# Cloned table rows made by a one-hot matmul instead of a trip through memory, and spans of 512 columns instead of 448, in the dense graph sums of a four-layer GNN

## Chip, core and metric

The kernel runs on one core of one Trainium2 chip. The metric is the device time of one launch in microseconds (us); lower is better. Before the change the median of three runs is 5094.93 us (5087.5 to 5095.85).

## What is computed

Node features x (3125 nodes, 128 features) pass through four graph layers over one list of 50000 edges (src, dst), each followed by a residual sum and a layer norm:

```
x = layernorm(x + arma(x))       # two ARMA convolutions, K=3 stacks, T=2 steps each, with batch norm
x = layernorm(x + gcn(x))        # out = segment_sum(norm * (x @ W)[src], dst) + b, self loops added
x = layernorm(x + rgcn(x))       # 9 relations, both directions, two layers
x = layernorm(x + neighbour(x))  # segment_sum(x[src], dst) @ Wn.T + bn + x @ Ws.T + bs
```

The change lies in the sums of the form `segment_sum(h[src], dst)`, where each pass sums one table h of 3125 rows of 128 values.

## The kernel before

Nodes are padded to NP = 3200 = 25 tiles of 128 (NT = 25; the last tile has LAST = 53 real nodes). `adjacency` counts the edges between every two nodes once and keeps the counts in memory as a matrix `pairs` of 3200 by 3200 fp16. A graph sum is then a dense product: `dense_stage` multiplies a table of rows by this matrix on TensorE.

A table value is fp32; it is split into PARTS = 3 bf16 parts whose sum is the value, and the three are multiplied in turn. For each tile m, TensorE makes 128 table rows in PSUM bank 7 (`table`, L1626, one or more fp32 products; absent where the rows are given), ScalarE rounds the first part (L1701), VectorE takes the rest (L1733, or L1731 without a scale), ScalarE rounds the second part (L1704), VectorE takes the third (L1736) and then increments `split`. TensorE then takes the tile: for each of three parts, seven matmuls (L1650), one per span of output columns, each accumulating in a PSUM bank of its own (banks 0 to 6). The weights of a matmul are the part (128 by 128), the moving data are the counts. The counts of a tile are one transfer on SyncE's queue (L1607) into a ring of four. In the last tile of a pass the spans are the outer loop, and after each span `summed` lets VectorE read that bank (`drain`, `finish`, L2282).

The stages and their passes (M) of 25 tiles: `sum_x` (1, rows given), `sum_arma2` (2; the trace calls it sum_arma), `sum_arma3` (3; also sum_arma), `sum_gcn` (1, with loops: three or six more short matmuls per tile against an identity, L1661), `sum_neighbour` (1, with an `own` term, L1684). That is 8 passes and 200 tiles.

**Spans.** The last span of `wide` ends at node N: six spans of 448 columns and one of 437, 3125 in all.

**Clones.** A pair count above 2048 is not exact in fp16. For such rows the padding rows of the last tile stand in: `heavy_stage` gives each a clone row, and the last tile's parts must hold in row 53 and above copies of the heavy nodes' rows. Before, GpSimd writes every tile's parts to memory after `split` (L1583, 25 writes a pass), waits for all of them, and fetches 128 rows by the list `clone_node` into the last tile's parts (L1585); TensorE waits for `fetched` ahead of the last tile.

**Order.** Each engine runs its list in order. TensorE makes tables up to AHEAD = 5 tiles ahead of the tile it sums (two at the start, then one extra per half tile until it is five ahead). The parts ring has HOLD = NT + 5 places. From the second pass on, VectorE drains the pass before right after it has split tile t = AHEAD - 2 = 3 of the new pass, and TensorE's first seven matmuls of the new pass wait for their bank's `evacuated`.

Of the kernel before, what the change touches and what calls it, by code (L numbers as in the profile page):

```python
# [16 lines left out]
P = 128  # L17
# [25 lines left out]
SPANS = -(-NP // SPAN)  # L43
WIDE = 448
BLOCKS_OF_PAIRS = NT * SPANS
# [6 lines left out]
def span(g):  # L52

    return slice(g * SPAN, min(g * SPAN + SPAN, NP))


def wide(g):

    return slice(g * WIDE, min(g * WIDE + WIDE, N))

# [1118 lines left out]
def heavy_stage(nc, k):  # L1179
# [4 lines left out]
    with Stage(nc, "heavy") as c:  # L1184
# [9 lines left out]
        found = c.sb("clone_node", [P, 2])  # L1194
        clone = c.sb("clone", [P, NT, P], BF16)
        ps = c.psum("ps", [P, 3, 512])
# [4 lines left out]
        def _(dve):  # L1201
            done = 0

            def then(inst):
# [19 lines left out]
            then(nc.vector.tensor_scalar(where[:, :], where[:, :], -1.0, None, ALU.add))  # L1224
            then(nc.vector.tensor_tensor(clone[:, :, :], k.iota[:, None, 0:P].to_broadcast([P, NT, P]),
                                         where[:, :, None].to_broadcast([P, NT, P]), ALU.is_equal))
            nc.vector.tensor_tensor(clone[0:LAST, NT - 1, :], clone[0:LAST, NT - 1, :], k.ident16[0:LAST, :],
                                    ALU.add).then_inc(cloned, 1)
# [4 lines left out]
        @block.tensor  # L1233
        def _(pe):
            pe.wait_ge(ready, 1)
            nc.tensor.matmul(ps[:, 0, 0:NT], ones[:, :], heavy16[:, :], start=True, stop=True)
            nc.tensor.matmul(ps[:, 1, 0:NT], before[:, :], heavy16[:, :], start=True, stop=True).then_inc(counted, 1)
            pe.wait_ge(cloned, 1)
            for t in range(NT):
                last = nc.tensor.matmul(ps[:, 2, 0:2], clone[:, t, :], place[:, t, :], start=(t == 0),  # L1240
                                        stop=(t == NT - 1))
            last.then_inc(placed, 1)
# [305 lines left out]
def dense_stage(nc, k, tag, pairs, passes, scale, finish, rows=None, own=None, loops=False, loads=(), beside=None):  # L1548
# [9 lines left out]
    RING = 4  # L1558
    HOLD = NT + 5
    AHEAD = 5  # L1560
    with Stage(nc, tag) as c:
# [4 lines left out]
        streamed = c.sems(*(f"streamed{j}" for j in range(RING)))  # L1566
        tabled, headed, rested, second, split, used, summed, evacuated, step, loaded = c.sems(
            "tabled", "headed", "rested", "second", "split", "used", "summed", "evacuated", "step", "loaded")
        kept, fetched = k.rows_kept, k.rows_fetched
        kept_before, fetched_before = k.rows_moved * NT, k.rows_moved  # L1570
        k.rows_moved += M
# [44 lines left out]
        def _(pe):  # L1616
# [12 lines left out]

            tables = 0  # L1630

            def tables_up_to(end):

                nonlocal tables
                while tables < min(end, TOTAL):
                    table(tables)
                    tables += 1

            tables_up_to(2)
            for n in range(TOTAL):  # L1640
                b, t = divmod(n, NT)
                pe.wait_ge(streamed[n % RING], 16 * (n // RING + 1))
                pe.wait_ge(split, n + 1)
                if t == NT - 1:
                    pe.wait_ge(fetched, 16 * (fetched_before + b + 1))

                def add(part, g, start, stop):

                    here = wide(g)
# [4 lines left out]
                def add_loops():  # L1654

                    here = slice(t * P, min(t * P + P, N))
                    edges = [here.start, *(g * WIDE for g in range(SPANS) if here.start < g * WIDE < here.stop), here.stop]
                    for part in range(PARTS):
                        for first, end in zip(edges, edges[1:]):
                            g, at = divmod(first, WIDE)  # L1660
                            last = nc.tensor.matmul(ps[:, g, at:at + end - first],  # L1661
                                                    parts[:, n % HOLD, part * P:part * P + P],
                                                    k.ident16[:, first - here.start:end - here.start],
                                                    start=False, stop=False, skip_group_check=True)
                    return last

                if t < NT - 1:
                    for part in range(PARTS):
                        for g in range(SPANS):
                            if b and t == 0 and part == 0:  # L1670
                                pe.wait_ge(evacuated, (b - 1) * SPANS + g + 1)
                            last = add(part, g, t == 0 and part == 0, False)
                        if part == 0:
                            tables_up_to(min(n + AHEAD, 2 * n + 3))
                    if loops:
                        last = add_loops()
                    last.then_inc(used, 1)
                else:
                    if loops:
                        add_loops()  # L1680
                    for g in range(SPANS):
                        here = wide(g)
                        if own is not None:
                            nc.tensor.matmul(ps[:, g, 0:here.stop - here.start], own[1], own[0][:, here],  # L1684
                                             start=False, stop=False)
                        for part in range(PARTS):
                            last = add(part, g, False, part == PARTS - 1)
                        last.then_inc(summed, 1)
                tables_up_to(min(n + 1 + AHEAD, 2 * n + 4))

        @block.scalar
        def _(act):
            for m in range(TOTAL):
# [4 lines left out]
                if m >= HOLD:  # L1698
                    wait_used(act, m - HOLD)
                    act.wait_ge(fetched, 16 * (fetched_before + (m - HOLD) // NT + 1))  # L1700
                nc.scalar.activation(here[:, 0:P], value(m), ACT.Copy,  # L1701
                                     scale=1.0 if scale is None else scale[:, t:t + 1]).then_inc(headed, 1)
                act.wait_ge(rested, m + 1)
                nc.scalar.copy(here[:, P:2 * P], rest[:, m % 2, :]).then_inc(second, 1)  # L1704

        @block.vector
        def _(dve):
# [9 lines left out]
            def drain(b):  # L1717

                for g in range(SPANS):
                    here = wide(g)  # L1720
                    dve.wait_ge(summed, b * SPANS + g + 1)
                    finish(b, here, ps[:, g, 0:here.stop - here.start], then, evacuated)

            for m in range(TOTAL):
# [7 lines left out]
                else:  # L1732
# [155 lines left out]
def setup(nc, c):  # L1888
# [15 lines left out]
    k.dinv = sb("dinv", [P, NT])  # L1904
    k.dinv_loop = sb("dinv_loop", [P, NT])
    k.clone_node = sb("clone_node", [P, 1], I32)
# [3 lines left out]
    k.rows_kept = nc.alloc_semaphore("table_rows_kept")  # L1910
    k.rows_fetched = nc.alloc_semaphore("table_rows_fetched")
    k.rows_moved = 0
    k.cloned = nc.alloc_semaphore("clone_rows_fetched")
# [361 lines left out]
def scaled(nc, k, target):  # L2275
# [3 lines left out]
    def finish(b, here, part, then, evacuated):  # L2279
        if here.stop == N:  # L2280
            nc.vector.memset(target[:, b, N:NP], 0.0)
        nc.vector.tensor_tensor(target[:, b, here], part, k.dinv_row[:, here], ALU.mult).then_inc(evacuated, 1)  # L2282
# [264 lines left out]
def gnn_kernel(nc, A, out):  # L2547
    dram = {name: nc.dram_tensor(name, (rows, width), dt, kind="Internal").ap()
            for name, rows, width, dt in (
                ("arma1", NP, K * HID, F32), ("by_src", NP, R * D, F32), ("by_dst", NP, R * D, F32),  # L2550
                ("exact", NP, NP, U16), ("rows", NP, PARTS * P, BF16), ("pairs", NP, NP, FP16))}
    with ExitStack() as c:
        k = setup(nc, c)
        k.table_rows = dram["rows"]
        with Stage(nc, "graph") as g:
# [38 lines left out]
```

## Time and profile before

| | us |
|---|---|
| median of three runs | 5094.93 |
| runs | 5087.5, 5095.85, 5094.93 |
| the profiled execution's own time | 5087.5 |
| its span, first to last instruction | 5086.2 |

The span is shorter than the own time by 1.3 us, which lie around the first and the last instruction. The profile page and the trace are of that one execution. TensorE has two rows there: PE is the matmuls, PEld the weight loads, which overlap with them. Matmuls are pipelined, so the duration of one is longer than the distance to the next; the distance is what counts in a stream.

### The profile page before, as it was taken

How to read it: one execution, taken by the hardware profiler on the slowest of the kernel's cores; microseconds unless marked ns; L12 is line 12 of the kernel's file. 1: busy time of each engine (PE TensorE's matmuls, PEld its weight loads, DVE VectorE, ACT ScalarE, POOL GpSimd, SP SyncE). 2: the span in 40 equal slices, each digit the busy share in tenths (PEclk: the TensorE clock that was granted, in tenths of full speed). 3: DMA queues.
4: the chain of work that ended last, by engine and by line, in shares of the span. 5: the costliest groups of instructions: out<-in, count | busy, mean ns of one | idle time of the engine just before them, and what ended most of it. 6: DMA issues, size and time to landing. Idle time of an engine off the chain costs nothing. (4 is left out here: it accounts for less than half of the span.)

```text
span 5086.2 us, 60811 instructions
## 1 busy us (share of the span) xinstructions
PE 3733.6 (73%) x16870; PEld 2409.4 (47%) x16871; DVE 2487.1 (49%) x3877; ACT 966.3 (19%) x2688; POOL 2036.5 (40%) x2254
## 2 busy tenths in 40 slices
PE   5977856598999959999988677676667544444459
PEld 2544522256555525555554465565555433433345
DVE  7989977505888871112325644344436522222221
ACT  2937746423000031111221000000001000000011
POOL 0000000102777701011000577777772777777731
PEclk7978979899999979999988855555558755555569
DMA  0000023525888807356344422222225322222215
GB/s 18 0 0 0 0 91 142 211 91 185 295 294 292 296 24 237 124 191 223 132 149 154 169 52 53 53 53 53 53 53 191 124 53 53 53 53 52 53 55 166
DMA packets 162006, 576.87 MB, mean 113 GB/s; under 512 B 44321, under 2 KB 56194, under 8 KB 161613
## 3 DMA queue, kind: packets, MB, share of 16 engines
q0 software_dynamic: 97200, 308.78, 19.8%
q1 hardware_dynamic: 64278, 265.76, 14.7%
q8 instruction: 73, 1.20, 0.1%
q14 instruction: 65, 0.52, 0.0%
q10 hardware_dynamic: 390, 0.60, 0.0%
HBM read 443.46 MB, written 131.51 MB: 113 GB/s over the span
## 5 line engine op out<-in xcount | busy, mean ns | idle before, releaser
L2140 PE MATMUL ps_sum_rgcn<-gathered_rgcn,select_sum_rgcn 128*128 x3328 | 998.9, 449 | 683.0 <-DMA gathered_rgcn<-by_dst,row 370.9
L2140 PEld LDWEIGHTS ps_sum_rgcn<-gathered_rgcn,select_sum_rgcn 128*128 128x128 f32 x3328 | 779.1, 314 | 759.2 <-issue 754.6
L2055 POOL DMA_INDIRECT gathered_rgcn<-by_dst,row x782 | 741.5, 948 | 238.2 <-issue 230.9
L2055 POOL DMA_INDIRECT gathered_rgcn<-by_src,row x686 | 647.6, 944 | 245.3 <-issue 200.4
L718 PE MATMUL ps_sum_arma<-gathered_sum_arma,select_sum_arma 128*128 128x384 f32 x1664 | 551.0, 491 | 19.3 <-DMA gathered_sum_arma<-arma,other 16.2
L704 POOL DMA_INDIRECT gathered_sum_arma<-arma,other x416 | 393.7, 946 | 377.9 <-POOLq L790 211.4
L1650 PE MATMUL ps_sum_arma<-pair_counts_sum_arma,parts_sum_arma 128*128 128x448 f16 x2625 | 519.4, 354 | 5.1 <-DMA pair_counts_sum_arma<-pairs 5.1
L2209 DVE TENSOR_TENSOR select_sum_rgcn<-one_hot_sum_rgcn,ps_coef_sum_rgcn 128x2048 f32<-128x2048 bf16 x52 | 119.0, 2288 | 680.6 <-PE ps_sum_rgcn L2140 680.5
L718 PEld LDWEIGHTS ps_sum_arma<-gathered_sum_arma,select_sum_arma 128*128 128x128 f32 x1664 | 308.2, 190 | 262.0 <-issue 65.5
L752 DVE TENSOR_TENSOR acc_arma_end<-acc_arma_end,ps_sum_arma 128x768 f32 x416 | 396.8, 954 | 55.6 <-PE ps_sum_arma L718 34.3
L2173 ACT COPY sums_sum_rgcn<-ps_sum_rgcn 128x128 f32<-128x128 f32 x100 | 26.6, 266 | 1868.3 <-PE ps_sum_rgcn L2140 1868.3
L1650 PEld LDWEIGHTS ps_sum_arma<-pair_counts_sum_arma,parts_sum_arma 128*128 128x128 bf16 x2625 | 257.8, 98 | 226.1 <-DMA pair_counts_sum_arma<-pairs 5.6
L2064 PE MATMUL ps_turn_sum_rgcn<-ident,one_hot_sum_rgcn 128*128 128x128 bf16 x832 | 245.8, 303 | 150.5 <-issue 106.7
L489 PE MATMUL ps_sort<-chunk_one_hot_sort,high_one_hot_sort 128*128 128x416 f16 (+1 forms) x816 | 284.4, 349 | 57.2 <-DVE group_one_hot_sort L447 57.2
L2186 DVE COPY turned_sum_rgcn<-ps_turn_sum_rgcn 128x1024 bf16<-128x1024 bf16 x104 | 71.6, 689 | 504.7 <-PE ps_got_sum_rgcn L2071 473.1
L474 ACT ACTIVATE low_one_hot_sort<-place_one_hot_sort,low_in_sort 128x128 f16<-128x128 f16 (+1 forms) x816 | 299.0, 425 | 94.1 <-DVE place_one_hot_sort L447 93.9
L1583 POOL DMA_DIRECT2D rows<-parts_sum_arma x125 | 67.7, 542 | 569.0 <-DVE parts_sum_arma L1736 561.2
L493 PE MATMUL ps_sort<-chunk_one_hot_sort,low_one_hot_sort 128*128 128x416 f16 (+1 forms) x816 | 282.9, 347 | 0.0
L1733 DVE SCALAR_TENSOR_TENSOR rest_sum_arma<-ps_sum_arma,dinv,parts_sum_arma 128x128 f32<-128x128 f32 x125 | 43.8, 350 | 435.0 <-ACT parts_sum_arma L1701 435.0
L1457 PE MATMUL ps_pairs<-target_one_hot_pairs,source_one_hot_pairs 128*128 128x512 f16 x576 | 167.9, 433 | 106.4 <-ACT ps_pairs L1469 37.8
L2181 DVE TENSOR_TENSOR one_hot_sum_rgcn<-local,ps_iota_sum_rgcn 128x2048 bf16<-128x2048 f32 x104 | 237.4, 2283 | 7.8 <-DVE select_sum_rgcn L2209 2.5
L495 PE MATMUL ps_sort<-group_one_hot_sort,local_one_hot_sort 128*128 128x225 f16 (+1 forms) x816 | 215.6, 264 | 0.0
(444 smaller groups left out, 5202.1 us busy)
## 6 DMA issues: line engine op xcount, KB each, us to landing
pair_counts_sum_arma<-pairs SPq DMA_DIRECT2D x125, 800.0 KB, 4.4
by_src<-rows_rgcn_src_table SPq DMA_DIRECT2D x50, 576.0 KB, 2.8
by_dst<-rows_rgcn_dst_table SPq DMA_DIRECT2D x50, 576.0 KB, 3.8
exact<-whole_pairs SPq DMA_DIRECT2D x25, 800.0 KB, 3.4
pairs<-whole_pairs POOLq DMA_DIRECT2D x25, 800.0 KB, 5.1
pair_counts_sum_x<-pairs SPq DMA_DIRECT2D x25, 800.0 KB, 4.4
pair_counts_sum_gcn<-pairs SPq DMA_DIRECT2D x25, 800.0 KB, 4.3
air_counts_sum_neighbour<-pairs SPq DMA_DIRECT2D x25, 800.0 KB, 4.3
```

What stands on the lines that cost most here:

```text
L474: nc.scalar.activation(self.low[e, parity, u // 2, :, u % 2], place, ACT.Copy, scale=o.low_in[e, bass.ds(i * U + u, 1)]).then_inc(self.wei ...
L489: nc.tensor.matmul(self.ps[:, 0, 0:C], self.high[e, parity, pair, :, at], chunk, start=False, stop=False)
L493: nc.tensor.matmul(self.ps[:, 1, 0:C], self.low[e, parity, pair, :, at], chunk, start=False, stop=False)
L495: nc.tensor.matmul(self.ps[:, 2, 0:self.G], self.local[e, parity, pair, :, at], self.group[e, parity, pair, :, at], start=False, stop=Fals ...
L704: nc.gpsimd.indirect_dma_start(got[:, n % PLACES, :], None, table, bass.IndirectOffsetOnAxis(ap=rows[:, n:n + 1], axis=0)).then_inc(arrive ...
L718: last = nc.tensor.matmul(ps[:, (u % RING) * BANKS + b, 0:W], select[:, u, :], got[:, u % PLACES, b * W:b * W + W], start=True, stop=True)
L752: nc.vector.tensor_tensor(row.rearrange("p a (b w) -> p (a b) w", w=W), row.rearrange("p a (b w) -> p (a b) w", w=W), part, ALU.add).then_ ...
L1650: return nc.tensor.matmul(ps[:, g, 0:here.stop - here.start], parts[:, n % HOLD, part * P:part * P + P], count[:, n % RING, here], start=s ...
L2055: nc.gpsimd.indirect_dma_start(got[:, n % PLACES, :], None, table, bass.IndirectOffsetOnAxis(ap=o.row[:, n % C:n % C + 1], axis=0)).then_i ...
L2064: inst = nc.tensor.transpose(ps_turn[:, half, v, :], hot[:, parity, half * OCTET + v, :], k.ident16[:, :])
L2140: nc.tensor.matmul(ps[:, bass.ds(slot, P)], select[:, parity, u, :], rows[:, bass.ds(place, D)], start=False, stop=False, skip_group_check ...
L2181: nc.vector.tensor_tensor(hot[:, parity, :, :], k.local[:, bass.ds(first, U), None].to_broadcast([P, U, P]), ps_iota[:, None, 0:P].to_broa ...
```

## The change

The clone rows are made on TensorE. A one-hot matrix `clone` (25 tiles of 128 by 128 bf16, with the identity for the 53 real rows of the last tile), so far a temporary of `heavy_stage`, is kept for the whole kernel. In each pass, ahead of tile 23 and once tile 24 is split, 25 matmuls with this matrix as weights and the tiles' parts (384 columns) as moving data accumulate in bank 7, and ScalarE copies the result over the last tile's parts. The writes of rows, the fetch and their semaphores go, and with them everything GpSimd did in the stage. The spans become 512 columns over all 3200 (six of 512, one of 128). AHEAD becomes 2 with one table per tile after it, HOLD NT + 3, and the drain comes after tile t = AHEAD - 1 = 1 of the new pass.

```
-    HOLD = NT + 5
-    AHEAD = 5
+    HOLD = NT + 3
+    AHEAD = 2
...
-        @block.gpsimd
-        def _(gp):
-
-            for b in range(M):
-                if b:
-                    gp.wait_ge(fetched, 16 * (fetched_before + b))
-                for t in range(NT):
-                    m = b * NT + t
-                    gp.wait_ge(split, m + 1)
-                    gp.dma_start(k.table_rows[t * P:t * P + P, :], parts[:, m % HOLD, :]).then_inc(kept, 16)
-                gp.wait_ge(kept, 16 * (kept_before + (b + 1) * NT))
-                nc.gpsimd.indirect_dma_start(
-                    parts[:, (b * NT + NT - 1) % HOLD, :], None, k.table_rows[:, :],
-                    bass.IndirectOffsetOnAxis(ap=k.clone_node[:, 0:1], axis=0)).then_inc(fetched, 16)
...
-            tables_up_to(2)
+            for m in range(AHEAD):
+                table(m)
             for n in range(TOTAL):
                 b, t = divmod(n, NT)
+                if t == NT - 2:
+                    pe.wait_ge(split, b * NT + NT)
+                    for v in range(NT):
+                        last = nc.tensor.matmul(ps[:, 7, P:P + PARTS * P], k.clone[:, v, :],
+                                                parts[:, (b * NT + v) % HOLD, :], start=(v == 0), stop=(v == NT - 1))
+                    last.then_inc(cloned, 1)
                 pe.wait_ge(streamed[n % RING], 16 * (n // RING + 1))
                 pe.wait_ge(split, n + 1)
                 if t == NT - 1:
-                    pe.wait_ge(fetched, 16 * (fetched_before + b + 1))
+                    pe.wait_ge(refilled, b + 1)
...
-                    here = wide(g)
+                    here = span(g)
...
-                        if part == 0:
-                            tables_up_to(min(n + AHEAD, 2 * n + 3))
...
-                tables_up_to(min(n + 1 + AHEAD, 2 * n + 4))
+                if t == NT - 2:
+                    pe.wait_ge(refilled, b + 1)
+                table(n + AHEAD)
...
-                    act.wait_ge(fetched, 16 * (fetched_before + (m - HOLD) // NT + 1))
...
+                if t == NT - 1:
+                    act.wait_ge(cloned, b + 1)
+                    nc.scalar.copy(here, ps[:, 7, P:P + PARTS * P]).then_inc(refilled, 1)
...
-                if b and t == AHEAD - 2:
+                if b and t == AHEAD - 1:
                     drain(b - 1)
```

With `span` the loop matmuls (L1661) never cross a span's edge, so they are always three a tile, and `finish` no longer clears the target's padding.

## Rows read from the trace of the kernel before

**Rows 1.** The profile's page: busy time, share and instructions of each engine.

```profile
PE 3733.6 (73%) x16870; PEld 2409.4 (47%) x16871; DVE 2487.1 (49%) x3877; ACT 966.3 (19%) x2688; POOL 2036.5 (40%) x2254
```

**Rows 2.** Busy time by stretch: sum_arma3, three passes; clock, DMA share and GB/s last.

```profile
2180.00:2510.00 330.00, 324.38 (x1751) 181.32 (x1750) 61.37 (x178) 52.81 (x155) 43.58 (x78) 0.99 0.62 210
```

**Rows 3.** Costliest groups: the dense matmuls of sum_arma2 and sum_arma3.

```profile
L1650 PE MATMUL ps_sum_arma<-pair_counts_sum_arma,parts_sum_arma 128*128 128x448 f16 x2625 | 519.4, 354 | 5.1 <-DMA pair_counts_sum_arma<-pairs 5.1
```

**Rows 4.** Order of time: one tile inside sum_arma3; start us, duration us.

```profile
2307.73 0.38 PE L1626 MATMUL ps_sum_arma<-w_arma,outT_arma_mid 128*128 128x128 f32 x2
2307.95 4.12 PE L1650 MATMUL ps_sum_arma<-pair_counts_sum_arma,parts_sum_arma 128*128 128x448 f16 x21
2308.15 0.37 ACT L1701 ACTIVATE parts_sum_arma<-ps_sum_arma,dinv 128x128 bf16<-128x128 f32 x1 [3.10 <-PE ps_sum_arma L1626]
2308.55 0.35 DVE L1733 SCALAR_TENSOR_TENSOR rest_sum_arma<-ps_sum_arma,dinv,parts_sum_arma 128x128 f32<-128x128 f32 x1 [3.17 <-ACT parts_sum_arma L1701]
2308.93 0.30 ACT L1704 CAST parts_sum_arma<-rest_sum_arma 128x128 bf16<-128x128 f32 x1 [0.42 <-DVE rest_sum_arma L1733]
2309.26 0.29 DVE L1736 TENSOR_TENSOR parts_sum_arma<-rest_sum_arma,parts_sum_arma 128x128 bf16<-128x128 f32 x1 [0.36 <-ACT parts_sum_arma L1704]
2309.85 0.54 POOL L1583 DMA_DIRECT2D rows<-parts_sum_arma  x1 [3.64 <-DVE parts_sum_arma L1736]
2311.91 0.38 PE L1626 MATMUL ps_sum_arma<-w_arma,outT_arma_mid 128*128 128x128 f32 x2
```

**Rows 5.** Sum_gcn's 128-column matmuls in order; min/median/max ns of loads and of matmuls of two widths.

```profile
2636.81 0.33 PE L1661 MATMUL ps_sum_gcn<-ident,parts_sum_gcn 128*128 128x128 bf16 x3
2636.98 0.44 PE L1626 MATMUL ps_sum_gcn<-w_gcn,xT 128*128 128x128 f32 x2
...
L1661 PEld LDWEIGHTS ps_sum_gcn<-ident,parts_sum_gcn x84: 95/98/98, 2596.5 to 2697.9; 128*128 128x128 bf16 x84
...
L1650 PE MATMUL ps_sum_arma<-pair_counts_sum_arma,parts_sum_arma x2625: 348/352/581, 1905.7 to 2503.3; 128*128 128x448 f16 x188
...
L1457 PE MATMUL ps_pairs<-target_one_hot_pairs,source_one_hot_pairs x576: 379/385/634, 680.6 to 954.3; 128*128 128x512 f16 x192
```

**Rows 6.** Order of time, start of sum_gcn: TensorE waits for a VectorE result.

```profile
2586.98 0.35 DVE L1733 SCALAR_TENSOR_TENSOR rest_sum_gcn<-ps_sum_gcn,dinv_loop,parts_sum_gcn 128x128 f32<-128x128 f32 x1 [2.68 <-ACT parts_sum_gcn L1701]
...
2587.48 0.74 PE L1626 MATMUL ps_sum_gcn<-w_gcn,xT 128*128 128x128 f32 x2 [0.94 <-DVE rest_sum_gcn L1733]
```

**Rows 7.** Order of time, from the first to the second pass of sum_arma3.

```profile
2292.44 0.29 DVE L1736 TENSOR_TENSOR parts_sum_arma<-rest_sum_arma,parts_sum_arma 128x128 bf16<-128x128 f32 x1 [0.36 <-ACT parts_sum_arma L1704]
2292.65 3.27 DVE L2282 TENSOR_TENSOR outT_arma_mid<-ps_sum_arma,dinv_row 128x448 f32<-128x448 f32 x6
...
2295.31 4.22 PE L1650 MATMUL ps_sum_arma<-pair_counts_sum_arma,parts_sum_arma 128*128 128x448 f16 x21
...
2295.93 0.55 DVE L2282 TENSOR_TENSOR outT_arma_mid<-ps_sum_arma,dinv_row 128x437 f32<-128x437 f32 x1
```

**Rows 8.** The fetch L1585: start in sum_gcn, landing of all eight; sum_gcn's last tile.

```profile
L1585 POOL DMA_INDIRECT parts_sum_gcn<-rows,clone_node x1: 996/996/996, 2686.0 to 2686.0; - x1
...
DMA to landing us min/median/max: 3.0/3.8/4.3
...
2697.95 4.12 PE L1650 MATMUL ps_sum_gcn<-pair_counts_sum_gcn,parts_sum_gcn 128*128 128x448 f16 x21
```

**Rows 9.** Start of sum_arma3: TensorE by 2 us (busy, clock, DMA); its first matmuls.

```profile
2184.00:2186.00 2.00, 0.92 (x4) 1.00 0.40 80
2186.00:2188.00 2.00, 0.00 (x0) 1.00 1.00 384
2188.00:2190.00 2.00, 1.26 (x4) 0.54 1.01 390
2190.00:2192.00 2.00, 2.00 (x9) 0.61 1.01 420
...
2188.74 2.79 PE L1650 MATMUL ps_sum_arma<-pair_counts_sum_arma,parts_sum_arma 128*128 128x448 f16 x7 [2.75 <-DMA pair_counts_sum_arma<-pairs]
```

More of the change, by code:

```diff
@@ L43 @@
 SPANS = -(-NP // SPAN)
-WIDE = 448
 BLOCKS_OF_PAIRS = NT * SPANS
@@ L54, in span @@
     return slice(g * SPAN, min(g * SPAN + SPAN, NP))
-def wide(g):
-    return slice(g * WIDE, min(g * WIDE + WIDE, N))
 class Chip:
@@ L1194, in heavy_stage @@
         found = c.sb("clone_node", [P, 2])
-        clone = c.sb("clone", [P, NT, P], BF16)
         ps = c.psum("ps", [P, 3, 512])
@@ L1224, in _ @@
             then(nc.vector.tensor_scalar(where[:, :], where[:, :], -1.0, None, ALU.add))
-            then(nc.vector.tensor_tensor(clone[:, :, :], k.iota[:, None, 0:P].to_broadcast([P, NT, P]),
+            then(nc.vector.tensor_tensor(k.clone[:, :, :], k.iota[:, None, 0:P].to_broadcast([P, NT, P]),
                                          where[:, :, None].to_broadcast([P, NT, P]), ALU.is_equal))
-            nc.vector.tensor_tensor(clone[0:LAST, NT - 1, :], clone[0:LAST, NT - 1, :], k.ident16[0:LAST, :],
+            nc.vector.tensor_tensor(k.clone[0:LAST, NT - 1, :], k.clone[0:LAST, NT - 1, :], k.ident16[0:LAST, :],
                                     ALU.add).then_inc(cloned, 1)
@@ L1239, in _ @@
             for t in range(NT):
-                last = nc.tensor.matmul(ps[:, 2, 0:2], clone[:, t, :], place[:, t, :], start=(t == 0),
+                last = nc.tensor.matmul(ps[:, 2, 0:2], k.clone[:, t, :], place[:, t, :], start=(t == 0),
                                         stop=(t == NT - 1))
@@ L1566, in dense_stage @@
         streamed = c.sems(*(f"streamed{j}" for j in range(RING)))
[L1567 to L1571, printed above, removed]
-        block = c.block()
-        @block.gpsimd
-        def _(gp):
-            for b in range(M):
-                if b:
-                    gp.wait_ge(fetched, 16 * (fetched_before + b))
-                for t in range(NT):
-                    m = b * NT + t
-                    gp.wait_ge(split, m + 1)
-                    gp.dma_start(k.table_rows[t * P:t * P + P, :], parts[:, m % HOLD, :]).then_inc(kept, 16)
-                gp.wait_ge(kept, 16 * (kept_before + (b + 1) * NT))
-                nc.gpsimd.indirect_dma_start(
-                    parts[:, (b * NT + NT - 1) % HOLD, :], None, k.table_rows[:, :],
-                    bass.IndirectOffsetOnAxis(ap=k.clone_node[:, 0:1], axis=0)).then_inc(fetched, 16)
+        tabled, headed, rested, second, split, cloned, refilled, used, summed, evacuated, step, loaded = c.sems(
+            "tabled", "headed", "rested", "second", "split", "cloned", "refilled", "used", "summed", "evacuated",
+            "step", "loaded")
+        block = c.block()
         def value(m):
@@ L1628, in table @@
                 last.then_inc(tabled, 1)
[L1630 to L1637, printed above, removed]
-            tables_up_to(2)
+            for m in range(AHEAD):
+                table(m)
             for n in range(TOTAL):
                 b, t = divmod(n, NT)
+                if t == NT - 2:
[4 more added lines that the diff above has]
+                    last.then_inc(cloned, 1)
                 pe.wait_ge(streamed[n % RING], 16 * (n // RING + 1))
@@ L1652, in add @@
                                             count[:, n % RING, here], start=start, stop=stop)
[L1654 to L1665, printed above, removed]
                 if t < NT - 1:
@@ L1672, in _ @@
                             last = add(part, g, t == 0 and part == 0, False)
-                        if part == 0:
-                            tables_up_to(min(n + AHEAD, 2 * n + 3))
                     if loops:
-                        last = add_loops()
+                        for part in range(PARTS):
+                            at = t * P % SPAN
+                            last = nc.tensor.matmul(ps[:, t * P // SPAN, at:at + P],
+                                                    parts[:, n % HOLD, part * P:part * P + P], k.ident16[:, :],
+                                                    start=False, stop=False, skip_group_check=True)
                     last.then_inc(used, 1)
@@ L1679, in _ @@
                     if loops:
-                        add_loops()
+                        for part in range(PARTS):
+                            at = t * P % SPAN
+                            nc.tensor.matmul(ps[:, t * P // SPAN, at:at + P],
+                                             parts[:, n % HOLD, part * P:part * P + P], k.ident16[:, :],
+                                             start=False, stop=False, skip_group_check=True)
                     for g in range(SPANS):
-                        here = wide(g)
+                        here = span(g)
                         if own is not None:
@@ L1719, in drain @@
                 for g in range(SPANS):
-                    here = wide(g)
+                    here = span(g)
                     dve.wait_ge(summed, b * SPANS + g + 1)
@@ L1905, in setup @@
     k.dinv_loop = sb("dinv_loop", [P, NT])
+    k.clone = sb("clone", [P, NT, P], BF16)
     k.clone_node = sb("clone_node", [P, 1], I32)
@@ L2279, in finish @@
     def finish(b, here, part, then, evacuated):
-        if here.stop == N:
-            nc.vector.memset(target[:, b, N:NP], 0.0)
         nc.vector.tensor_tensor(target[:, b, here], part, k.dinv_row[:, here], ALU.mult).then_inc(evacuated, 1)
@@ L2550, in gnn_kernel @@
                 ("arma1", NP, K * HID, F32), ("by_src", NP, R * D, F32), ("by_dst", NP, R * D, F32),
-                ("exact", NP, NP, U16), ("rows", NP, PARTS * P, BF16), ("pairs", NP, NP, FP16))}
+                ("exact", NP, NP, U16), ("pairs", NP, NP, FP16))}
     with ExitStack() as c:
         k = setup(nc, c)
-        k.table_rows = dram["rows"]
         with Stage(nc, "graph") as g:
```

3 lines of the change are left out of this document (removed).

## The prediction

> **What bounds the kernel now.** I read the page first for the share of each engine: no engine fills the span, TensorE comes nearest with 73% [rows 1], so the question is what ends last inside the five dense stages, the only ones the change touches. Second, the stretches of those stages by engine. In sum_arma3 TensorE is busy 324.38 of 330 us at a granted clock of 0.99 (nearly all of it the upper level, 2.4 GHz), VectorE 61 and ScalarE 53 us; the DMA share is 0.62 [rows 2]. Third, the groups: the 2625 dense matmuls of sum_arma2 and sum_arma3 have only 5.1 us of idle time ahead of them, all at the stages' first tiles [rows 3]. Fourth, one tile in order of time [rows 4]. The table starts at 2307.73, the 21 matmuls at 2307.95, the next table at 2311.91: 0.22 us and 3.96 us, 4.18 us a tile with no gap. The 21 matmuls stream 9375 columns, 188.6 ns for a mean of 446.4 columns each. So inside these stages TensorE's stream is the bound, and what is put on it or makes it wait is paid in full. Everything around it is cover: the split chain ends 1.82 us after its table's start (2309.26 + 0.29 - 2307.73) inside 4.18 us, and TensorE needs its result tiles later.
>
> **What is removed.** The 25 row writes a pass cost GpSimd 0.54 us each [rows 4], an engine with nothing else to do here. The fetch in sum_gcn starts at 2686.0 and lands at most 4.3 us later, at 2690.3; the last tile's dense matmuls start at 2697.95 [rows 8]. TensorE never waited for it, so taking it away gives nothing: 0. A row write is 128 x 384 x 2 bytes = 96 KB beside 128 x 3200 x 2 bytes = 800 KB of counts; at the start of a stage, where the first counts hold TensorE up [rows 9], two of them (192 KB at some 390 GB/s, 0.5 us) compete. Bounds for five stages: 0 to -2.5 us. The first counts are issued earlier than the rows, so I take -1.
>
> **Wider spans: +19.0 us.** A tile now streams 3 x 3200 = 9600 columns. The only 512-column fp16 matmuls of before stand in another stage with gaps between them, so their distance is no price; I go by the line through two others. Three 128-column bf16 matmuls take 2636.81 to 2636.98, about 55 ns each [rows 5]; 446.4 columns take 188.6 ns. That is 0.42 ns a column, so 512 columns take 216 ns. The durations agree: at least 379 ns for 512 columns against a median of 352 for 448, 27 ns for 64 columns [rows 5]. A tile: 18 x 216.1 + 3 x 55 = 4.055 us against 3.96, +0.095 us, times 200 tiles = 19.0 us. Bounds: if nothing but the columns counted (225 at 0.4167 ns), 18.8; if the 128-column matmul were held by the load of the next weights, see the rivals. The nine extra loop matmuls that go in sum_gcn, and 75 more columns of the own term in sum_neighbour, are about 0.1 us each and cancel. VectorE has the same number of drain instructions; the last, of 128 columns, follows a longer one: about +0.1 us a stage end, which I leave out.
>
> **The clone product: +32.5 us.** 25 matmuls of 384 columns a pass. By the same line 55 + 256 x 0.42 = 162.4 ns each, 4.06 us a pass, eight passes: 32.5 us. Their weight load of 98 ns [rows 5] lies under the 162. Bounds: 32.0 by the columns alone, and 37.7 at the 188.6 ns of a whole 446-column matmul. It runs on the engine that is the bound and nothing else of that engine goes away for it. ScalarE's copy of 384 columns lies beside tile 23, 4 us long; the next pass's first table waits for it and so does the last tile, both behind tile 23, hence 0. Without that cover it would be some 0.6 us a pass.
>
> **The wait for `split` ahead of the clone product: +12.3 us.** This is what the shorter lead does. Table 24 is issued after tile 22, and the next thing in TensorE's list is the wait for tile 24's split. Behind it in the list are the product, tile 23 and all that follows. The chain ends 1.82 us after the table's start [rows 4]; TensorE goes on about 0.15 us after a VectorE result (2586.98 + 0.35 = 2587.33 to 2587.48) [rows 6]; 0.22 us of it the table itself covers. 1.82 + 0.15 - 0.22 = 1.75 us a pass. It falls on seven passes; in sum_x the rows are given and all tiles are split long before. 12.3 us. Bounds: 1.6 to 1.9 us each, 11 to 13.5. Inside a pass the lead of two is enough: table n+2 follows tile n, tile n+1 covers 4 us of the 1.82.
>
> **The drain between passes: +12.5 us.** Before, tile 3 of the new pass is split before the last tile's sums end, so VectorE drains bank after bank as they are summed: the seventh drain starts at 2295.93 and the first tile of the new pass takes 4.22 instead of 4.12 us, a loss of 0.1 [rows 7]. Now the drain stands behind the split of the new pass's tile 1, whose table TensorE issues only after the old pass's last matmul. Count from that table's start. The third part starts at 1.53 [rows 4], the first drain 0.21 later (2292.44 to 2292.65) at 1.74. Drains follow each other at (2295.93 - 2292.65) / 6 = 0.547 us for 448 columns. A drain of 437 columns takes 0.55 and the VectorE operation L1736 of 128 columns 0.29 [rows 7], 0.84 ns a column, so 64 more columns make it 0.60. The seventh, of 128 columns, starts at 1.74 + 6 x 0.60 = 5.34, ends 0.29 later at 5.63, and TensorE's seventh matmul can start at 5.78. Unhindered it would start at 0.22 + 6 x 0.216 = 1.52. Loss 4.26, less the 0.1 of before: 4.16 us at each of the three boundaries (one in sum_arma2, two in sum_arma3), 12.5 us. Bounds: 3.8 to 4.6 each, 11.5 to 14.
>
> **The clock: +3 us.** At the start of sum_arma3 the granted clock was 1.00 while TensorE was busy 0.92 of 2 us and in the 2 idle us after that, then 0.54 and 0.61, that is 1.2 GHz for most of 4 us; its first seven matmuls took 2.79 us [rows 9], where seven at the full clock take 7 x 0.189 + 0.16 = 1.48: 1.3 us lost. So a wait of 1.75 us behind full work should not lower the clock, and I count 0 for it. A boundary is more like that start: some 2.3 us idle, then a third busy for 3.6 us. Bounds per boundary 0 to 1.3, as half of the slow stretch falls where TensorE waits anyway; I take 1.0, 3 us in all. The Trainium skill (TensorE: Matmul & The Clock Gate, "HAM oscillation — how this bites in real kernels") says that idle time between bursts of matmuls brings the half clock back and that every burst pays for it again. By that rule applied to every new wait, the seven split waits would each cost what the boundary does; that is the first rival.
>
> **Sum.** -1 + 19.0 + 32.5 + 12.3 + 12.5 + 3 = 78.3 us. On the profiled execution's own time that is 5087.5 + 78.3 = 5165.8. It was the fastest of the three runs, 7.4 under their median; I forecast the median: 5094.9 + 78.3 = 5173.
>
> **Rivals.**
> 1. The half clock comes after every new wait. For it: the start of sum_arma3 shows that the fall comes some time after the idleness. Against: 1.00 was held through the first 4 us there. Price: 7 x 1.3 = 9 us for the split waits, and 1 more for the boundaries: 5183.
> 2. Weight loads show behind the 128-column matmuls. A load's row is 98 ns long and the matmul over it 55. If the load were in the way, each of 600 such matmuls would cost up to 43 ns more: 26 us, 5199. Against: three loads of 98 ns and three matmuls at 55 ns apart in the same stream [rows 5]. The same page of the Trainium skill ("Back-to-back issue gap") gives about 81 ns as the sustained distance at 128 columns with loads, by which, as an estimate, these 600 would cost 16 us more than mine, and about 131 ns at 512, by which the wide spans would be far cheaper than the 448 of now. The row of one tile speaks against both, with 188.6 ns for 446 columns, as do the three at 55 ns.
> 3. The waits are absorbed. Had TensorE the last split in time and the drains overlapped, only columns and product would stay: -1 + 19 + 32.5 = 50.5, 5145. Against: the order of the list; nothing but the table's own 0.22 us stands between table 24 and the wait.
> 4. The other side: the transfers set the pace. If a tile's period were its traffic, 96 of 896 KB would go, 0.45 us of 4.18, times 200 tiles: 90 us; the product and the waits would be hidden by the ring of four: 5005. This decides as soon as 896 KB take more than 4.18 us, below some 215 GB/s. For it: landing in 4.4 us, with four under way. Against: no idle time ahead of the matmuls but at stage starts, and 420 GB/s when the ring fills [rows 3, 9].
>
> **How the numbers follow.** Forecast 0.75, with 5160 to 5181 as its own range; rival 1 0.10; rival 2 0.05; rival 3 0.05; rival 4 0.01; the remainder is sizes off in ways not listed. The range that leaves out no more than two in ten: from 5157 (the own time 5087.5 with the low bounds, 70) to 5188 (rival 1 with the high bounds). Within 0.2% (10 us), about what a measurement of this kernel can tell from no change, nothing but a mishap falls: 0.01. Slower 0.97, faster 0.02.
>
> **What would show it.** In the changed profile: a tile period of 4.27 to 4.28 us in sum_arma3; 200 matmuls of 128x384 about 162 ns apart; ahead of the first of them 1.75 us of idle time on the third part (L1736's successor), absent in sum_x; about 4.3 us between a pass's first tile and what it would take, with drains 0.60 us apart; a clock below 1.00 behind boundaries only; ScalarE's copy ended before tile 23 does; GpSimd empty; and equal times for the stages outside. It would be wrong if the clone matmuls were not paced by columns, if 512-column matmuls were slower than the line, or if stages outside moved.

## The result, and the profile after

| | before | changed |
|---|---|---|
| median of four runs, us | 5095.38 | 5175.60 |
| lowest and highest | 5087.5, 5095.85 | 5169.16, 5179.24 |
| ratio of the runs, 95% interval | | 1.0157 [1.0143, 1.0171] |
| span of the profiled execution | 5086.2 | 5169.9 |

The change costs 80.2 us; 5173 was forecast. The page of the changed kernel, answering to [rows 1]:

```profile
span 5169.9 us, 61002 instructions
PE 3797.4 (73%) x17060; PEld 2393.7 (46%) x17062; DVE 2488.8 (48%) x3871; ACT 969.2 (19%) x2696; POOL 1922.2 (37%) x2046
```

TensorE is 64 us busier. The stretch that holds sum_arma3 after, answering to [rows 2] with the same columns (the stage itself has moved and grown, so the window is longer):

```profile
2180.00:2550.00 370.00, 356.39 (x1780) 180.40 (x1779) 53.83 (x158) 56.54 (x159) 0.00 (x0) 0.98 0.49 165
```

GpSimd is empty there, the transfers take less of the time (0.49), and TensorE, full before but for the start, now has gaps. From a stage's first instruction to its last, or to the first of the next stage, in the two traces:

| us | before | changed | difference |
|---|---|---|---|
| sum_x | 106.7 | 112.5 | +5.8 |
| sum_arma2 | 217.6 | 241.8 | +24.2 |
| sum_arma3 | 320.5 | 361.2 | +40.7 |
| sum_gcn | 120.8 | 129.5 | +8.7 |
| sum_neighbour | 117.0 | 126.3 | +9.3 |
| all else | 4203.6 | 4198.6 | -5.0 |

So the five dense stages grew by 88.7 us, which is more than the whole; all else is 5.0 us shorter, within what it differs by between executions (below). The two profiled executions lie 7.9 and 4.5 us under their medians, so their spans differ by 83.7 us and the medians by 80.2. The lines of the dense sums are now L1624, the table L1602, the split L1669, L1704, L1672, L1707, the product L1613 and the copy L1675.

**A tile.** Order of time on the changed kernel inside sum_arma3, answering to [rows 4]; PEld is the weight load of the table:

```profile
2396.17 0.30 PEld L1602 LDWEIGHTS ps_sum_arma<-w_arma,outT_arma_mid 128*128 128x128 f32 x2
2396.22 0.44 PE L1602 MATMUL ps_sum_arma<-w_arma,outT_arma_mid 128*128 128x128 f32 x2
...
2396.50 4.22 PE L1624 MATMUL ps_sum_arma<-pair_counts_sum_arma,parts_sum_arma 128*128 128x512 f16 x21
...
2400.55 0.44 PE L1602 MATMUL ps_sum_arma<-w_arma,outT_arma_mid 128*128 128x128 f32 x2
```

The 21 matmuls take 4.05 us (2396.50 to 2400.55), as forecast (4.055). But the table takes 0.28 us where it took 0.22: the period is 4.33, not 4.275. The loads of the table's weights start only 0.05 us ahead of its first matmul. The row of the two loads is 0.30 us long and one load 0.19 (below), so the second starts 0.11 us after the first, while the 128-column matmul that they run beside gives only 0.055: a difference of 0.055, which is what the table takes longer.

**The product and the wait ahead of it**, first pass of sum_arma3, in order of time:

```profile
2319.83 0.44 PE L1602 MATMUL ps_sum_arma<-w_arma,outT_arma_mid 128*128 128x128 f32 x2
...
2321.42 0.29 DVE L1707 TENSOR_TENSOR parts_sum_arma<-rest_sum_arma,parts_sum_arma 128x128 bf16<-128x128 f32 x1 [0.36 <-ACT parts_sum_arma L1672]
...
2321.77 4.24 PE L1613 MATMUL ps_sum_arma<-parts_sum_arma,clone 128*128 128x384 bf16 x25 [1.50 <-DVE parts_sum_arma L1707]
...
2325.84 4.22 PE L1624 MATMUL ps_sum_arma<-pair_counts_sum_arma,parts_sum_arma 128*128 128x512 f16 x21
2326.04 0.48 ACT L1675 CAST parts_sum_arma<-ps_sum_arma 128x384 bf16<-128x384 f32 x1 [4.66 <-PE ps_sum_arma L1613]
```

From the table to the product 1.94 us, of which the table itself takes 0.28: 1.66 us lost. The product takes 4.07 us (2321.77 to 2325.84), 162.8 ns a matmul. ScalarE's copy ends at 2326.52, three microseconds ahead of the next table.

**The boundary between passes**, answering to [rows 7]:

```profile
2334.22 0.44 PE L1602 MATMUL ps_sum_arma<-w_arma,outT_arma_mid 128*128 128x128 f32 x2
...
2336.02 3.87 DVE L2249 TENSOR_TENSOR outT_arma_mid<-ps_sum_arma,dinv_row 128x512 f32<-128x512 f32 x7
...
2336.85 0.90 PE L1624 MATMUL ps_sum_arma<-pair_counts_sum_arma,parts_sum_arma 128*128 128x512 f16 x2 [2.19 <-DVE outT_arma_mid L2249]
...
2339.75 4.68 PE L1624 MATMUL ps_sum_arma<-pair_counts_sum_arma,parts_sum_arma 128*128 128x512 f16 x16 [0.21 <-DVE outT_arma_mid L2249]
...
2344.27 0.44 PE L1602 MATMUL ps_sum_arma<-w_arma,outT_arma_mid 128*128 128x128 f32 x2
```

and TensorE by 2 us over it (length, busy, granted clock, DMA share, GB/s):

```profile
2334.00:2336.00 2.00, 0.66 (x7) 1.00 0.36 70
2336.00:2338.00 2.00, 0.81 (x3) 1.00 0.83 333
2338.00:2340.00 2.00, 1.38 (x4) 0.87 0.02 6
2340.00:2342.00 2.00, 2.00 (x7) 0.50 0.00 0
2342.00:2344.00 2.00, 2.00 (x10) 0.78 0.00 0
```

From table to table 10.05 us instead of 4.33: 5.72 lost. The sixth matmul starts at 2339.75, where unhindered it would have at 2334.22 + 0.28 + 5 x 0.216 = 2335.58: 4.2 us are the wait for the split and the drain. The 16 matmuls from there take 4.52 us and would take 13 x 0.216 + 3 x 0.055 = 2.97 at the full clock: 1.5 us are the granted clock, which falls to 0.50, that is 1.2 GHz, after TensorE was busy 1.47 of the 4 us from 2334 and 1.38 of the next two. The other two boundaries lose 5.75 and 5.61; in both, too, the sixth matmul starts 5.53 us after the table.

Behind a split wait the clock holds. The same view at the product:

```profile
2320.00:2322.00 2.00, 0.50 (x4) 1.00 0.48 122
2322.00:2324.00 2.00, 2.00 (x14) 1.00 0.73 288
```

**The ledger.** Stream 0.093 x 200 = 18.6; table 0.056 x 144 = 8.1 (the 150 tables outside sum_gcn and sum_x, without the first two of each stage, which follow no tile); product 4.07 x 8 = 32.6; split waits 1.66 x 7 = 11.6; boundaries 5.72 + 5.75 + 5.61 less 0.1 each = 16.8. Together 87.7 us against 88.7 in the stages. The 1.0 left is not assigned; differences of that size lie in the stages' first tiles, partly at the half clock (in sum_arma3 the 21 matmuls of the first tile took 5.73 us before, with a table between them, and 7.02 after).

### The profile page after: what moved, and what is told of

It reads as the page before. It is cut to its first block and busy times, and to the rows that moved or that the text cites. A ratio compares the mean times of both kernels' runs of the same rounds, so it can differ in the third digit from the quotient of the medians.

```text
span 5169.9 us, 61002 instructions
## 1 busy us (share of the span) xinstructions
PE 3797.4 (73%) x17060; PEld 2393.7 (46%) x17062; DVE 2488.8 (48%) x3871; ACT 969.2 (19%) x2696; POOL 1922.2 (37%) x2046
## 5 line engine op out<-in xcount | busy, mean ns | idle before, releaser
L2024 POOL DMA_INDIRECT gathered_rgcn<-by_src,row x686 | 647.3, 944 | 245.4 <-issue 202.4
L712 PE MATMUL ps_sum_arma<-gathered_sum_arma,select_sum_arma 128*128 128x384 f32 x1664 | 551.9, 491 | 20.9 <-DMA gathered_sum_arma<-arma,other 18.6
L1624 PE MATMUL ps_sum_arma<-pair_counts_sum_arma,parts_sum_arma 128*128 128x512 f16 x2625 | 539.6, 361 | 14.0 <-DVE outT_arma_mid L2249 5.8
L2465 POOL DMA_INDIRECT gathered_rgcn<-by_src,row x96 | 92.3, 962 | 1161.3 <-POOLq L784 1132.7
L746 DVE TENSOR_TENSOR acc_arma_end<-acc_arma_end,ps_sum_arma 128x768 f32 x416 | 396.9, 954 | 57.4 <-PE ps_sum_arma L712 35.8
L1624 PEld LDWEIGHTS ps_sum_arma<-pair_counts_sum_arma,parts_sum_arma 128*128 128x128 bf16 x2625 | 249.2, 99 | 278.6 <-issue 19.1
L1704 DVE SCALAR_TENSOR_TENSOR rest_sum_arma<-ps_sum_arma,dinv,parts_sum_arma 128x128 f32<-128x128 f32 x125 | 43.8, 351 | 511.2 <-ACT parts_sum_arma L1669 511.2
```

The costliest lines, as they stand in the source:

```text
L712: last = nc.tensor.matmul(ps[:, (u % RING) * BANKS + b, 0:W], select[:, u, :], got[:, u % PLACES, b * W:b * W + W], start=True, stop=True)
L746: nc.vector.tensor_tensor(row.rearrange("p a (b w) -> p (a b) w", w=W), row.rearrange("p a (b w) -> p (a b) w", w=W), part, ALU.add).then_ ...
L2024: nc.gpsimd.indirect_dma_start(got[:, n % PLACES, :], None, table, bass.IndirectOffsetOnAxis(ap=o.row[:, n % C:n % C + 1], axis=0)).then_i ...
```

## The experiments

All kernels carry one edit outside the dense stages, so they are compared with a base of their own. I give for each the median of its four runs and, from its profile, the length of the five dense stages together, which is free of what the other stages do. A first group (the base, the changed base, spans only, product only) was measured together, then the four edits of the changed base, then the kernel without the trip with the base once more. The kernel before ran beside each of the three groups, with medians of 5094.62, 5095.58 and 5096.03 us, so the groups compare to within 1.5 us.

**The base.**

```
-                    pe.wait_ge(freed, ring[3 * v + 1])
+                    nc.tensor.reg_alu(free, ring[3 * v + 1], 0, ALU.max)
+                    pe.wait_ge(freed, free)
```

(and the same at the three other waits of this kind).

> The kernel before, with one register instruction (the larger of a loaded value and 0) ahead of each wait whose threshold is loaded from memory: in the pair counts and in the two typed sums of the rgcn layer. All kernels below carry this edit, so that this one is their base. It touches none of the dense stages. Expected: the dense stages as before (sum_arma3 320.5 us from its first table to the next stage's first matmul, tile period 4.18 us); the stages edited 0 to 40 us longer, as some 7200 instructions of TensorE come in, of which most lie in waits for gathers.

5154.98 us, 60 above before (ratio 1.0121 [1.0104, 1.0138]), more than the 40 I allowed; dense stages 884.0 us (before 882.6). 50 us of it lie ahead of sum_x. So a number of it is not compared with that of the kernel before, but only with the others here.

> The base once more, for the comparison on the same chip: the same as the first time within 5 us, the dense stages together within 2 us of 884.0, the differences in the starts of stages, whose first tile runs partly at the half clock.

5153.53 us, dense stages 881.6, a little outside the 2 us that I allowed. Two executions of the same kernel thus differ by 2.4 us in the dense stages. Over all the profiles made with the base's edit, everything outside the dense stages takes 4260.2 to 4270.8 us: differences under 10 us in a median may lie there.

**The changed kernel on this base.**

> The changed kernel with the same edit of the loaded waits. Expected over the base: the same +80 us as between the two kernels themselves, with 4.33 us a tile, and the stages outside the dense sums within 5 us of the base's.

5234.55 us, +79.6 over the base; dense stages 971.8, +87.8. The total is as expected; the stages outside are not: they took 9.4 us less (4260.2 against 4269.6) where I allowed 5. The kernels that share this one's dense sums in the main took 4263.7 to 4270.8 there, so it looks like a low value of what varies; whether a part of it comes from the change was not tested. Set against this low value, the medians of the kernels below that start from the changed base show less gain than their dense stages do.

The kernel with this edit is called the changed base below.

**Spans only.**

```
-WIDE = 448
+WIDE = 512
...
-    return slice(g * WIDE, min(g * WIDE + WIDE, N))
+    return slice(g * WIDE, min(g * WIDE + WIDE, NP))
```

> The base with spans of 512 over 3200 columns and nothing else; fetch, lead of five and early drain stay. Theory (a short last span of 128 columns uncovers the fp32 weight load of the table that follows it): the 21 matmuls take 4.05 us, the table 0.28 instead of 0.22, +0.093 us x 200 + 0.055 us x 150 tables (not in sum_x, which has none, nor in sum_gcn, where a 128-column matmul stands ahead of the table already) = +27 us. Rival (the table costs more because of the short lead or the lack of a table inside the tile): table stays at 0.22, +19 us.

5177.61 us, +22.6 over the base; dense stages 909.0, +25.0 over the base's profile and +27.4 over its second. In order of time on this kernel, table (L1633) and stream (L1657):

```profile
2061.18 0.44 PE L1633 MATMUL ps_sum_arma<-ident,hT_arma 128*128 128x128 f32 x2
2061.46 4.22 PE L1657 MATMUL ps_sum_arma<-pair_counts_sum_arma,parts_sum_arma 128*128 128x512 f16 x21
2065.51 0.44 PE L1633 MATMUL ps_sum_arma<-ident,hT_arma 128*128 128x128 f32 x2
```

The table takes 0.28 us with the old lead and the old order too. The span does it, not the lead: the theory holds and the rival (0.22) falls. The median alone (+22.6, between +27 and +19) would not have told them apart.

**Product only.** The main lines of the edit:

```
+                        if t == NT - 2 and part == 1:
+                            pe.wait_ge(split, b * NT + NT)
...
+                            for v in range(NT):
+                                last = nc.tensor.matmul(ps[:, 7, P:P + PARTS * P], k.clone[:, v, :],
+                                                        parts[:, (b * NT + v) % HOLD, :], start=(v == 0), stop=(v == NT - 1))
+                            last.then_inc(cloned, 1)
```

> The base with the clone product on TensorE instead of the row writes and the fetch, spans of 448, lead of five and early drain kept, the product placed inside tile 23 after its second part, where all it needs is long done. Theory: the product costs its columns, 25 x 162.8 ns = 4.07 us a pass, and nothing else: +32.6 us. Rival (the product as such, in a bank of tables, brings waits or a slower stream): clearly more, towards the +80 of the whole change.

5183.29 us, +28.3 over the base; dense stages 914.1, +30.1 (+32.5 over the second profile). In order of time, table (L1619), stream (L1643), product (L1672):

```profile
2064.14 2.80 PE L1643 MATMUL ps_sum_arma<-pair_counts_sum_arma,parts_sum_arma 128*128 128x448 f16 x14
2066.78 4.23 PE L1672 MATMUL ps_sum_arma<-parts_sum_arma,clone 128*128 128x384 bf16 x25
2070.84 1.48 PE L1643 MATMUL ps_sum_arma<-pair_counts_sum_arma,parts_sum_arma 128*128 128x448 f16 x7
```

No wait ahead of it, 4.06 us long: its columns and nothing else. The rival is out.

**The short span first** (changed base).

```
-                        for g in range(SPANS):
+                        for g in ((SPANS - 1, *range(SPANS - 1)) if t else range(SPANS)):
```

> The changed base with the short span first instead of last among a part's seven, in tiles 1 to 23. Theory (uncovered fp32 weight load behind the 128-column matmul): the table falls back from 0.28 to 0.22 us behind 135 tiles outside sum_gcn, -7.4 us. Rival (the longer table has another cause): 0.

5227.56 us, -7.0; dense stages 963.7, -8.1. Table L1609, stream L1631 (a merged row bears the shape of its first instruction, now the short one), and the loads of the second table:

```profile
2160.51 0.38 PE L1609 MATMUL ps_sum_arma<-ident,hT_arma 128*128 128x128 f32 x2
2160.72 4.22 PE L1631 MATMUL ps_sum_arma<-pair_counts_sum_arma,parts_sum_arma 128*128 128x128 f16 x21
2164.78 0.38 PE L1609 MATMUL ps_sum_arma<-ident,hT_arma 128*128 128x128 f32 x2
...
2164.56 0.41 PEld L1609 LDWEIGHTS ps_sum_arma<-ident,hT_arma 128*128 128x128 f32 x2
```

4.06 us of stream and 0.21 of table: 4.27, the period forecast. The loads now start 0.22 us ahead of the matmul, under a 512-column one. The same 21 matmuls in another order give the 0.06 us back, and over all tables of sum_arma2, sum_arma3 and sum_neighbour 7.5 us, where 7.4 were expected; the rest of the 8.1 is within the 2.4 us of two executions.

**The drain early** (changed base).

```
-                if b and t == AHEAD - 1:
+                if b and t == AHEAD - 2:
```

> The changed base with the drain after the split of the new pass's tile 0 instead of tile 1, whose table is issued ahead of the old pass's last tile. Theory: the three boundaries lose all of their 5.6 to 5.75 us but 0.1, slow clock included: -16.8 us. Rival (the drain's own 0.60 us a span paces TensorE anyway, only the wait for the split goes): -1.8 us each, -5.5 us.

5219.65 us, -14.9; dense stages 952.6, -19.2. The boundary in sum_arma2:

```profile
2078.78 4.22 PE L1631 MATMUL ps_sum_arma<-pair_counts_sum_arma,parts_sum_arma 128*128 128x512 f16 x21
...
2080.30 3.87 DVE L2263 TENSOR_TENSOR aggT_arma_begin<-ps_sum_arma,dinv_row 128x512 f32<-128x512 f32 x7
...
2082.83 0.44 PE L1609 MATMUL ps_sum_arma<-ident,hT_arma 128*128 128x128 f32 x2
2083.11 4.22 PE L1631 MATMUL ps_sum_arma<-pair_counts_sum_arma,parts_sum_arma 128*128 128x512 f16 x21
2087.16 0.44 PE L1609 MATMUL ps_sum_arma<-ident,hT_arma 128*128 128x128 f32 x2
```

The drain begins 2.8 us before the new pass's stream starts, and the new pass's first tile takes 4.33 us like any other. The rival's -5.5 is out: the seven drains of 0.6 us cost nothing once they start on time. The 2.4 us beyond the theory's 16.8 lie in the first tiles of sum_arma2 and sum_arma3, whose 21 matmuls took 7.06 and 6.80 us in the changed base's execution and 5.85 and 5.65 in this one, partly at the half clock in both.

**The product inside tile 23** (changed base): the wait for `split` and the 25 matmuls moved from ahead of the tile to behind its second part, as in the product-only kernel.

> The changed base with the clone product moved from ahead of tile 23 to behind its second part. Theory: tile 24 is split by then, the wait of 1.66 us goes in seven passes: -11.6 us, and ScalarE's copy still ends ahead of the next table. Rival (the wait only moves, to the copy that the next table waits for): 0 to -5 us.

5229.34 us, -5.2, with runs from 5221.85 to 5235.67; dense stages 958.6, -13.2. The median alone would rather fit the rival. The profile decides, stream L1625, product L1638:

```profile
2066.31 2.87 PE L1625 MATMUL ps_sum_arma<-pair_counts_sum_arma,parts_sum_arma 128*128 128x512 f16 x14
2069.01 4.23 PE L1638 MATMUL ps_sum_arma<-parts_sum_arma,clone 128*128 128x384 bf16 x25
2073.08 1.51 PE L1625 MATMUL ps_sum_arma<-pair_counts_sum_arma,parts_sum_arma 128*128 128x512 f16 x7
2074.43 0.44 PE L1609 MATMUL ps_sum_arma<-ident,hT_arma 128*128 128x128 f32 x2
...
2078.76 0.44 PE L1609 MATMUL ps_sum_arma<-ident,hT_arma 128*128 128x128 f32 x2
2081.39 6.30 PE L1625 MATMUL ps_sum_arma<-pair_counts_sum_arma,parts_sum_arma 128*128 128x512 f16 x21 [2.19 <-DVE aggT_arma_begin L2263]
2087.52 0.44 PE L1609 MATMUL ps_sum_arma<-ident,hT_arma 128*128 128x128 f32 x2
```

The wait is gone and did not move: the product follows the stream without a gap, and the table after it comes on time. The boundaries, which this kernel leaves as they were, took 8.76, 10.81 and 9.47 us here against 10.07, 9.93 and 9.88 in the changed base. In all six the sixth matmul starts 5.53 us after the table, so the waits are equal and the rest is the clock's share, which varies from one boundary to the next: in the one of 8.76 us the clock was at 0.50 from 2.7 to 6.1 us after the table, in part while TensorE waited, in the one of 10.81 us from 3.4 to 10.2.

**All three** (changed base).

> The changed base with all three edits. Theory: they add up, -35.8 us, and what remains over the base are the columns of spans and product: +18.6 + 32.6 = +51 us less the small difference outside the dense stages. Rival (they overlap): less than -30 us.

5204.44 us, -30.1; dense stages 933.9, -37.9 against -35.8. In the dense stages they add up (8.1 + 19.2 + 13.2 = 40.5 alone). The median alone lies at the edge of the rival; the other 8 us are outside the dense stages, 4269.6 us here against the low 4260.2 of the changed base. What remains over the base is 49.9 us in the dense stages, 49.5 in the medians: the columns (51.2).

**Without the trip through memory.** The base without the block on GpSimd and without every wait for `fetched`. It leaves out the clone rows.

> The base without the row writes, the fetch and the waits for them. It leaves out the clone rows, that is, the correction for nodes with a pair count above 2048; everything else is computed as before. Theory (the trip through memory was hidden whole): 0 to -2.5 us in the five dense stages together, by the first counts landing a little sooner. Rival (the writes cost the stream something all along, in transfers or in GpSimd's traffic): more than -5 us, spread over the tiles, whose period would fall below 4.18 us.

5155.52 us against 5153.53 of the base on the same chip; dense stages 881.9 against 881.6. In order of time, table (L1618) and stream (L1640):

```profile
2363.81 0.38 PE L1618 MATMUL ps_sum_arma<-w_arma,outT_arma_mid 128*128 128x128 f32 x2
2364.03 4.12 PE L1640 MATMUL ps_sum_arma<-pair_counts_sum_arma,parts_sum_arma 128*128 128x448 f16 x21
2367.99 0.38 PE L1618 MATMUL ps_sum_arma<-w_arma,outT_arma_mid 128*128 128x128 f32 x2
```

4.18 us with the writes or without. What the change took away was worth nothing that shows beside the 2.4 us of two executions. None of the kernels was faster than the kernel before.

## Why the prediction was right, and where a step was off

- **TensorE's stream is the bound, so every addition is paid in full.** Right. The ledger adds up to 87.7 of 88.7 us, and the three repairs and the two parts done alone give each its own share.
- **What is removed: -1.** Right within what can be seen: +0.3 us in the dense stages without the trip, in place of -1, where two executions of the base differ by 2.4.
- **Wider spans: +19.0.** The stream is right (18.6), the step as a whole is mis-sized. It counted the 21 matmuls and took the table behind them at its old 0.22 us. The table's fp32 weights load in 191 ns (the second row below); they used to load under a matmul of 437 columns and now find one of 128, 55 ns long. 0.056 us at 144 tables, 8.1 us: the step measures 27, and a tile's period 4.33 us where 4.27 to 4.28 was to show it. This is shown by the spans alone (+25.0 and +27.4) and by the short span first (-8.1). Rival 2 had the mechanism, uncovered weight loads behind the 128-column matmul, but priced it for the bf16 loads of the stream, where it does not happen, and the evidence was at hand: in sum_gcn before, a 128-column matmul stands ahead of each table, and the table there took 0.28 us (it starts at 2636.98, the stream behind it at 2637.25, the first row below).

```profile
2637.25 4.12 PE L1650 MATMUL ps_sum_gcn<-pair_counts_sum_gcn,parts_sum_gcn 128*128 128x448 f16 x21
...
L1602 PEld LDWEIGHTS ps_sum_arma<-w_arma,outT_arma_mid x150: 186/191/193, 2213.3 to 2559.1; 128*128 128x128 f32 x150
L1613 PEld LDWEIGHTS ps_sum_arma<-parts_sum_arma,clone x125: 94/98/99, 2014.5 to 2564.8; 128*128 128x128 bf16 x125
```

The other two rows, of the changed kernel, are the load durations (min/median/max ns): fp32 191, bf16 98, for the same 128 columns. The Trainium skill (TensorE: Matmul & The Clock Gate, "Weight-path perf modes — Fast Weight Load (FWL) and DoubleRow") says that the fast weight load is on for 128 weights of any type but fp32; by that rule, the trace agrees.
- **The clone product: +32.5.** Right: 4.07 us a pass, 32.6, in the changed kernel; 4.06 when done alone.
- **The wait for `split`: +12.3.** Right: 1.66 us seven times, 11.6, instead of 1.75. The table's own 0.28 us covers a little more than 0.22 did. None in sum_x.
- **The drain between passes: +12.5, and the clock: +3.** Right in mechanism, 16.8 instead of 15.5 together. The waits are 4.2 us as computed, with the drains 0.60 us apart; the clock took 1.5 us at the boundary looked at, where 1.0 was taken and 1.3 was the upper bound. The experiments show that this share moves: boundaries of equal waits were 8.76 to 10.81 us long.
- **The total.** 78.3 were forecast and 80.2 measured, and that they lie so close is partly luck, by misses that cancel. The dense stages cost 10.4 us more than the sum, of which the table is 8.1. Against that, in the profiled pair all else took 5.0 us less, which is within what it varies by and not shown to be a part of the change, and 3.4 us lie between the profiled pair and the medians.
- **Rival 1** (the half clock behind each new wait) is out: the granted clock is 1.00 behind the split wait, and the product takes 4.07 us in all seven passes that have one. **Rival 3** (waits absorbed) is out: 11.6 and 16.8 us were there and went when the waits were taken away. **Rival 4** (the transfers set the pace) is out: with 96 KB less a tile the period stays 4.18 us.
- The sustained distances quoted from the Trainium skill with rival 2 (TensorE: Matmul & The Clock Gate, "Back-to-back issue gap"), about 81 ns at 128 columns and 131 at 512, are not met: 18 matmuls of 512 and 3 of 128 take 4.05 us here, which is 18 x 216 + 3 x 55; by 131 and 81 they would take 2.6. The measurement decides.

## What to carry to other kernels

Work that runs on an idle engine and lands before it is needed can cost nothing, however roundabout (here 881.9 us of dense stages without it, 881.6 with it); moved to the engine that is the bound, it costs its columns. When a stream's last instruction is made short, look at what loads behind it. And a queue's lead is not only for the common case: check it where a consumer needs the newest item (the split wait) and where a second duty stands behind an item on another engine (the drain).

## What the runs showed of the hardware that I had not expected

- One more register instruction ahead of each matmul's wait (and of ScalarE's waits in the same stages; the two were not separated) cost 50 us ahead of sum_x, almost all in the pair counts with their 576 matmuls, and only 6 to 16 us in all stages after it, by the two pairs of profiles with and without it, though the typed sums hold 3328 such matmuls; these wait for gathers (in the kernel before TensorE is idle some 650 us for them). In the pair counts a run of eight matmuls took 2.04 us before and 2.72 with the edit, 0.09 us a matmul (the two rows are the kernel before and the base):

```profile
720.94 2.04 PE L1457 MATMUL ps_pairs<-target_one_hot_pairs,source_one_hot_pairs 128*128 128x512 f16 x8 [1.20 <-DVE target_one_hot_pairs L1439]
```

```profile
719.89 2.72 PE L1459 MATMUL ps_pairs<-target_one_hot_pairs,source_one_hot_pairs 128*128 128x512 f16 x8 [0.46 <-DVE target_one_hot_pairs L1439]
```

- The first tile of sum_arma2, 21 matmuls with no wait inside, took 7.06, 5.85 and 6.18 us in the changed base, with the early drain and with the product inside tile 23, though up to there these kernels differ at most in where sum_x's product stands. The full clock came back 5.8, 3.3 and 4.0 us after the first of them. In the two executions of the base, one and the same kernel, the tile took 6.85 and 5.83 us, with one table inside it. Small differences at stage starts should not be explained by an edit.
